# Weight products of a mixing block moved from the block into the last group of an attention loop

**Trace summary.** How to read it: one execution, slowest core, us unless ns; L and a number is a source line. 1 busy time by engine, 2 the same in 40 slices (tenths; PEclk the granted TensorE clock), 3 DMA queues, 4 the chain that set the end, 5 groups by cost and what they waited for, 6 DMA issues and landing times.

```text
span 1007.0 us, 15376 instructions
## 1 busy us (share of the span) xinstructions
PE 911.6 (91%) x6060; PEld 541.9 (54%) x6060; DVE 604.2 (60%) x1073; ACT 479.5 (48%) x951; POOL 105.7 (11%) x118
## 2 busy tenths in 40 slices
PE   6778899999999999999988899498999989988788
PEld 2344444444555555555444677354875854555656
DVE  5658587777875448888823686847414127188240
ACT  2322466777775557777787433223413110676111
POOL 3311011111000000000000100101000007155000
PEclk9989999999999999999999899678999989999889
DMA  9663843543422122223332500716508250000000
GB/s 358 167 203 126 251 117 101 152 138 115 131 64 75 32 54 64 74 64 113 121 121 96 213 1 1 251 42 217 222 26 321 93 167 1 1 1 2 0 1 21
DMA packets 66372, 108.68 MB, mean 108 GB/s; under 512 B 6902, under 2 KB 40438, under 8 KB 64374
## 3 DMA queue, kind: packets, MB, share of 16 engines
q1 hardware_dynamic: 64092, 100.35, 31.7%
q10 hardware_dynamic: 2208, 7.34, 1.8%
HBM read 93.77 MB, written 13.89 MB: 107 GB/s over the span
## 4 chain that ended last, share of the span: by engine, by line
PE 78%; DVE 8%; ACT 6%; issue 3%; DMA 3%; SPq 1%; POOL 0%; ACTq 0%; DVEq 0%
PE psum L1759 13%; PE psum L1741 10%; PE psum L1712 9%; PE psum L2116 6%; PE psum L2087 5%; PE psum L1876 5%; PE psum L1696 4%; PE psum L2179 4%; PE psum L1686 4%; PE psum L1889 3%; ACT arena L734 3%; DVE arena L1071 2%; DMA arena<-wvT 2%; PE psum L2227 2%; PE psum L2315 1%
## 5 line engine op out<-in xcount | busy, mean ns | idle before, releaser
L1071 DVE TENSOR_REDUCE arena<-psum 128x1 f32<-128x1024 f32 x256 | 300.6, 1219 | 111.3 <-PE psum L1712 111.2
L734 ACT ACTIVATE arena<-psum 128x512 f32<-128x512 f32 x512 | 264.5, 605 | 62.1 <-PE psum L1741 61.0
L1712 PE MATMUL psum<-arena 96*128 96x512 bf16 x512 | 151.5, 381 | 20.1 <-DVE arena L1071 11.3
L1741 PE MATMUL psum<-arena 99*128 99x256 bf16 x1024 | 160.2, 274 | 8.9 <-ACT arena L734 4.8
L1741 PEld LDWEIGHTS psum<-arena 99*128 99x128 bf16 x1024 | 79.5, 97 | 107.0 <-ACT arena L734 50.2
L1759 PE MATMUL psum<-arena 128*32 128x256 f32 x2048 | 136.8, 385 | 0.0
L1759 PEld LDWEIGHTS psum<-arena 128*32 128x32 f32 x2048 | 53.5, 109 | 75.4 <-ACT arena L734 36.9
L1686 PE MATMUL psum<-arena 128*128 128x512 f32 x128 | 65.0, 637 | 8.8 <-DMA arena<-ctxT 5.5
L1712 PEld LDWEIGHTS psum<-arena 96*128 96x128 bf16 x512 | 48.7, 98 | 38.9 <-DVE arena L1071 20.1
L627 POOL TENSOR_TENSOR arena<-arena 128x512 bf16<-128x512 f32 x34 | 41.6, 1223 | 206.7 <-DVE arena L1057 196.0
L1696 PE MATMUL psum<-arena 128*128 128x256 f32 x256 | 62.1, 387 | 0.0
(11 more groups left out here) (241 smaller groups left out, 972.9 us busy)
## 6 DMA issues: line engine op xcount, KB each, us to landing
arena<-kparts SPq DMA_DIRECT2D x192, 128.0 KB, 3.0
kparts<-arena SPq DMA_DIRECT2D x32, 384.0 KB, 3.3
arena<-ctxT SPq DMA_DIRECT2D x18, 512.0 KB, 5.4
arena<-ctx SPq DMA_DIRECT2D x2, 4096.0 KB, 15.3
arena<-mask SPq DMA_DIRECT2D x8, 1024.0 KB, 5.2
arena<-mask ACTq DMA_DIRECT2D x4, 1024.0 KB, 10.5
arena<-ctxT SPq DMA_DIRECT2D x1, 4096.0 KB, 14.1
arena<-ctxT SPq DMA_DIRECT2D x4, 1024.0 KB, 8.2
```

Source lines behind the costliest of these rows:

```text
L734: nc.scalar.activation(PR[step % 4][:, pair * CH:(pair + 1) * CH], ring_bank(slot), ACT.Exp)\
L1071: nc.vector.tensor_reduce(MX[g % 2][:, col:col + 1], unit_banks(n).rearrange("p b n -> p (b n)"), AX.X, ALU.max).then_inc(s_maxed, 1)
L1712: last = nc.tensor.matmul(out, q, KST[g % 2][0:ROWS, j, at], start=True, stop=not masked, skip_group_check=True)
L1741: last = nc.tensor.matmul(ring_heads(slot)[:, u, :], KST[gg % 2][0:KROWS, j, kc * P:(kc + 1) * P], QST[0:KROWS, G * g + j, b * S:(b + 1) * S],
```

**Starting point.**

| what | value |
|---|---|
| median of 3 runs | 1009.53 us (1006.78 to 1012.37) |
| the profiled execution: time, span | 1008.83 us, 1007.0 us |
| busy TensorE, VectorE, ScalarE, GpSimd | 911.6, 604.2, 479.5, 105.7 us |
| TensorE busy in 510 to 550 us (the last group) | 35.64 of 40 us, granted clock 1.00 |
| TensorE busy in 560 to 630 us (mixing block) | 65.11 of 70 us, granted clock 0.84 in the first 10 us, then 0.99 to 1.00 |
| TensorE busy in 640 to 660 us | 13.00 of 20 us, granted clock 0.50 |

**Task.**

```python
def _L0_attn_ref(x, norm_w, in_w, ...):      # DI = 512, DS = 16
    ...
    gate, val = (h[..., :DI], h[..., DI:])
    gate = jax.nn.sigmoid(gate)
    a = _dwconv(val, dwa_k, dwa_b, 1, 2)
    a = jnp.einsum('bld,ds->bls', a, A)
    a = jnp.einsum('bls,sd->bld', a, Bm)
    b = _dwconv(val, sym_k, sym_b, K_SYM // 2, K_SYM // 2)
    b = jax.nn.silu(b)
    b = _linear(b, pw_w, pw_b)
    a = _linear(a, ha_w, ha_b)
    b = _linear(b, hb_w, hb_b)
    y = jnp.concatenate([a, b], axis=-1)
    y = _linear(y, fuse_w, fuse_b)
    y = gate * y
    y = _linear(y, out_w, out_b)
    return residual + y
```

**Modification.** The products of weights and the bias columns leave mix() for a new function, called at the end of each of the 16 turns of the loop's last group: one product of the 16 for WHBPW in each turn, those for WHABM in turns 8 to 11, the bias columns in turns 12 to 14. VectorE copies them out of PSUM where ScalarE did. The weights they need are loaded earlier, to places of their own. In mix() the first branch of both sequences stands ahead of the second branch of the first sequence, on TensorE and, with its copies, on ScalarE.

```diff
@@ -224,8 +224,8 @@
 
         WIN = f32(16384, 2048).rearrange("p (c f) -> p c f", c=CT)
         WPW = f32(18432, 2048).rearrange("p (t f) -> p t f", t=IT)
-        WHA = f32(20480, 1024).rearrange("p (t f) -> p t f", t=IT)
-        WHB = f32(21504, 1024).rearrange("p (t f) -> p t f", t=IT)
+        WHA = f32(55168, 1024).rearrange("p (t f) -> p t f", t=IT)
+        WHB = f32(53120, 1024).rearrange("p (t f) -> p t f", t=IT)
         WFU = f32(22528, 2048).rearrange("p (t f) -> p t f", t=IT)
 
         W1RAW = f32(20480, 2048)
@@ -242,9 +242,9 @@
         CB = f32(33856, 2048).rearrange("p (m n) -> p m n", m=IT)
         SB = f32(35904, 2048).rearrange("p (m n) -> p m n", m=IT)
 
-        WHABM = f32(40512, 256)
-        WHBPW = f32(37952, 1024).rearrange("p (m f) -> p m f", m=IT)
-        HBBIAS = f32(40768, 2)
+        WHABM = f32(56192, 256)
+        WHBPW = f32(54144, 1024).rearrange("p (m f) -> p m f", m=IT)
+        HBBIAS = f32(56448, 2)
         AS = f32(40000, 512)
         YC = f32(31808, 2048).rearrange("p (m n) -> p m n", m=IT)
         YG = CB
@@ -394,7 +394,7 @@
             w_summed w_total w_quantised
             b_out x_ready
             c_in c_in_copied c_a_weights c_conv_b c_sigmoid c_silu c_a c_a_copied
-            c_habm c_habm_copied c_ha c_ha_copied c_hbpw c_hbpw_copied c_hb c_hb_copied c_fuse c_gated c_out
+            c_habm c_ha c_ha_copied c_hbpw c_folded c_hb c_hb_copied c_fuse c_gated c_out
             d_quant d_turned d_turned_copied d_up d_hidden d_gelu d_means d_centred d_gained d_quant2 d_turned2
             d_turned2_copied d_down
             e_q e_q_copied e_qc e_qc_copied e_cq e_cq_copied e_scores e_masked e_bias e_exp
@@ -546,16 +546,16 @@
             load(W2RAW.rearrange("p (c f) -> p c f", c=FT), by_part("w2T"), "raw_loaded")
             for copy in range(2):
                 load(BMT[:, :, copy * DS:(copy + 1) * DS], by_part("BmT"), "bm_loaded")
+            for dst, name in ((WPW, "wpw"), (WHB, "whbT"), (WHA, "whaT")):
+                load(dst, by_part(name), "bm_loaded")
             load(WIN, by_part("winT"), "mix_loaded")
-            load(WPW, by_part("wpw"), "mix_loaded")
 
             sp.wait_ge(pv_done, 7 * KC)
             load(WO, by_part("woT"), "rows_loaded")
             load(WOUT, by_part("woutT"), "rows_loaded")
             load(ROWS_T, t["rows"][:, 0:N_FFN_ROWS].broadcast_to((P, N_FFN_ROWS)), "rows_loaded")
             sp.wait_ge(on["w_quantised"], 6)
-            for dst, name in ((WHA, "whaT"), (WHB, "whbT"), (WFU, "wfuT")):
-                load(dst, by_part(name), "mix_loaded")
+            load(WFU, by_part("wfuT"), "mix_loaded")
 
             sp.wait_ge(pv_done, 8 * KC)
             load(CTXT[0], by_part_of(t["ctxT"][0]), "ctxt_loaded0")
@@ -634,17 +634,18 @@
                         pool.wait_ge(q_split, 4 * (f + 1))
                         low_part(query_piece(f))
 
+            pool.wait_ge(pv_done, (NG - 1) * KC)
+            nc.gpsimd.memset(ABIAS, 0.0).then_inc(on["c_a_weights"], 1)
             pool.wait_ge(pv_done, NG * KC)
 
             nc.gpsimd.memset(VAL[:, :, :, 0:4], 0.0).then_inc(on["c_a_weights"], 1)
             nc.gpsimd.memset(VAL[:, :, :, S + 4:PAD], 0.0).then_inc(on["c_a_weights"], 1)
-            pool.wait_ge(on["c_a_weights"], 2)
+            pool.wait_ge(on["c_a_weights"], 3)
 
 
             nc.gpsimd.memset(AWK, 0.0).then_inc(on["c_a_weights"], 1)
-            nc.gpsimd.memset(ABIAS, 0.0).then_inc(on["c_a_weights"], 1)
             pool.wait_ge(on["c_a_weights"], 4)
-            pool.wait_ge(on["bm_loaded"], 48)
+            pool.wait_ge(on["bm_loaded"], 96)
             for m in range(IT):
                 for k in range(TAPS_A):
                     nc.gpsimd.tensor_scalar(AWK[:, m, k, 0:DS], AW[:, m, :], col("dwa_k", TAPS_A * m + k), None,
@@ -803,9 +804,7 @@
             root()
             root()
             copy_turned(HTC, "norm_w")
-            act.wait_ge(on["c_habm"], 1)
-            signal(nc.scalar.activation(WHABM, psum[:, 4, 0:256], ACT.Copy), "c_habm_copied")
-            act.wait_ge(on["c_a_weights"], 2)
+            act.wait_ge(on["c_a_weights"], 3)
             def copy_in(b, first=0, last=8):
                 for j in range(first, last):
                     act.wait_ge(on["c_in"], 8 * b + j + 1)
@@ -821,12 +820,6 @@
                     act.wait_ge(on["c_conv_b"], 2 * TAPS_B * (2 * b + pair) + 2 * (TAPS_B - 1) + m % 2 + 1)
                     signal(nc.scalar.activation(SB[:, m, batch(b)], CB[:, m, batch(b)], ACT.Sigmoid), "c_sigmoid")
 
-            def copy_hbpw(pair):
-                act.wait_ge(on["c_hbpw"], 2 * pair + 2)
-                for m in (2 * pair, 2 * pair + 1):
-                    signal(nc.scalar.activation(WHBPW[:, m, :], psum[:, 2 + pair, m % 2 * 256:(m % 2 + 1) * 256],
-                                                ACT.Copy), "c_hbpw_copied")
-
             def copy_hb(b):
                 for m in range(2):
                     act.wait_ge(on["c_hb"], 2 * b + m + 1)
@@ -834,7 +827,7 @@
                                                 bias=HBBIAS[:, m:m + 1]), "c_hb_copied")
 
             def copy_a(b):
-                act.wait_ge(on["c_a"], 2 + b)
+                act.wait_ge(on["c_a"], 1 + b)
                 signal(nc.scalar.activation(AS[:, batch(b)], psum[:, 0, 0:S], ACT.Identity, bias=ABIAS), "c_a_copied")
 
             def copy_ha(b):
@@ -847,24 +840,15 @@
             copy_in(1, 0, 4)
             sigmoids(0, 0)
             copy_in(1, 4, 8)
-            copy_hbpw(0)
-            copy_hbpw(1)
-            act.wait_ge(on["c_hbpw"], IT + 1)
-            for m in range(2):
-                signal(nc.scalar.activation(HBBIAS[:, m:m + 1], psum[:, 1, 2 + m:3 + m], ACT.Identity,
-                                            bias=col("hb_b", m)), "c_hbpw_copied")
-            sigmoids(0, 1)
-            act.wait_ge(on["c_hbpw_copied"], IT + 2)
-            copy_hb(0)
-            act.wait_ge(on["c_a"], 1)
-            signal(nc.scalar.activation(ABIAS[0:DS, :], psum[0:DS, 1, 0:1], ACT.Copy), "c_a_copied")
-            act.wait_ge(on["c_a_copied"], 1)
+            act.wait_ge(on["c_folded"], 5)
             copy_a(0)
             copy_ha(0)
+            copy_a(1)
+            sigmoids(0, 1)
+            copy_ha(1)
+            copy_hb(0)
             sigmoids(1, 0)
-            copy_a(1)
             sigmoids(1, 1)
-            copy_ha(1)
             root(0, 2)
             copy_hb(1)
 
@@ -1140,6 +1124,20 @@
                     nc.vector.tensor_scalar(w, w, ROUND, 1.0, ALU.subtract, ALU.min).then_inc(signal, 1)
                     dve.wait_ge(signal, 3 * n + 2)
                     nc.vector.tensor_scalar(flat, w, -1.0, None, ALU.max).then_inc(signal, 1)
+
+            def copy_folded_weights():
+                folded = on["c_folded"]
+                for pair in range(2):
+                    dve.wait_ge(on["c_hbpw"], pair + 1)
+                    nc.vector.tensor_copy(WHBPW[:, 2 * pair:2 * pair + 2, :].rearrange("p m f -> p (m f)"),
+                                          psum[:, 2 + pair, :]).then_inc(folded, 1)
+                    if pair == 0:
+                        dve.wait_ge(on["c_habm"], 1)
+                        nc.vector.tensor_copy(WHABM, psum[:, 1, 0:256]).then_inc(folded, 1)
+                        nc.vector.tensor_tensor(HBBIAS, psum[:, 1, 256:258], COLT[:, COL_AT["hb_b"]:COL_AT["hb_b"] + 2],
+                                                ALU.add).then_inc(folded, 1)
+                        dve.wait_ge(on["c_a_weights"], 1)
+                        nc.vector.tensor_copy(ABIAS[0:DS, :], psum[0:DS, 1, 258:259]).then_inc(folded, 1)
 
 
             n = 0
@@ -1180,6 +1178,7 @@
                         split_keys(1, *keys_at(*before))
                 if gg == GROUPS - 1 and k == 5:
                     quantise_weights()
+                    copy_folded_weights()
             normalise(NG - 1)
 
 
@@ -1770,6 +1769,32 @@
                                                IDENT)
                 last.then_inc(ring_filled, 1)
 
+            def fold_weights(m):
+
+                out, k = divmod(m, IT)
+                if m == 0:
+                    pe.wait_ge(on["bm_loaded"], 96)
+                    pe.wait_ge(s_maxed, GROUPS * UNITS)
+                last = nc.tensor.matmul(psum[:, 2 + out // 2, out % 2 * 256:(out % 2 + 1) * 256],
+                                        WPW[:, k, out * P:(out + 1) * P], WHB[:, k, :], start=(k == 0),
+                                        stop=(k == IT - 1), skip_group_check=True)
+                if m % 8 == 7:
+                    last.then_inc(on["c_hbpw"], 1)
+                if out == 2:
+                    for g in range(4):
+                        nc.tensor.matmul(psum[32 * g:32 * g + 32, 1, 0:256], BMT[:, k, :], WHA[:, k, :],
+                                         start=(k == 0), stop=(k == IT - 1), tile_position=(0, 32 * g),
+                                         skip_group_check=True)
```

(58 more changed lines are left out.)

**Estimate beforehand.** The loop turn was taken as a serial cycle through TensorE and ScalarE, with VectorE becoming the mixing block's limit. 11.5 us added less 7.7 returned gives 3.8 us more: 1013.5 us, range 1007 to 1021.

**Effect.** Change in run time: +0.69%.

| | before | after |
|---|---|---|
| median, 19 runs each | 1009.53 us | 1016.17 us |
| ratio | | 1.0069, 95% interval 1.0054 to 1.0084 |
| span of the profiled execution | 1007.0 us | 1011.9 us |
| busy TensorE, VectorE, ScalarE, GpSimd | 911.6, 604.2, 479.5, 105.7 us | 913.0, 606.3, 478.0, 106.2 us |

The kernel became 6.6 us slower. Four marks cut the two traces into stages: the last turned maxima (the start of TensorE's last turning of row maxima, 508.12 us before and 506.26 us after), the load that the end of the loop releases (SyncE), the load that the last fusing product of the mixing block releases, and the store of the output.

What follows compares the result with a forecast made beforehand.

Steps and rivals of the forecast that it cites:

- the three outcomes: Whole kernel against the one before: faster 0.10, within half a per cent 0.50, slower 0.40.
- That nothing would be absorbed: Attention loop's last group: work appended to a turn delays the next first score product, so all 11.5 us are paid.
- The price of the work in the loop: Last group: 7.5 us weight products, 1.93 first-branch products, 1.84 bias columns, about 0.3 a third column product; together 11.5 us.
- What the block gives back: Mixing block: about 7.7 us, from VectorE's convolutions ending earlier and the second sequence's first branch moving.
- VectorE's convolutions were to end 3.5 us earlier: Mixing block: VectorE becomes the limit; its 4.24 us wait for the second sigmoid pair shrinks to about 0.8 us.
- The second sequence's first branch, some 4 us: Mixing block: this work, some 4 us, no longer lies between the gates and the first output product.
- the products for the first branch return nothing: Mixing block: their 1.93 us stood in the normalisation's shadow, so removing them gives no time back.
- named as a risk: Mixing block: TensorE holes of about 3 us before input products and gates may leave some products at half speed; unsized.

**Why the prediction was right in its direction and too small in its size.**

The prediction was 1013.5 us, 4.0 us more than before, range 1007 to 1021; measured were 1016.17 us, 6.6 us more. The range holds the time and the sign is right, but the likeliest of the three outcomes was named as "within half a per cent", and it came out slower by 0.69%.

**The main cause.** The weight products cost more in the attention loop than they return to the mixing block. Put at the end of each turn of the last group, they lengthen that group from 43.75 to 57.09 us, by 13.3 us; the mixing block gets 5.9 us shorter. With the products left out of the loop, and all else of the change kept, the kernel took 1003.86 us and the group 44.66 us: the loss is the products, not the earlier weight loads and not VectorE's copies.

**That nothing would be absorbed: right, and shown.** TensorE was idle for a tenth of the loop, yet a turn grew from 2.41 to 2.93 us for a product priced at 0.47 us, with ScalarE's idle time growing from 0.34 to 0.87 us. The prediction's reason was that the turn is a chain: first score product, ScalarE's first exponential, ring bank free, fourth score product, value products, next turn's first score product. What stands at its end delays everything. With the same products moved into the wait ahead of the fourth score product, a plain turn was 2.42 us again, the group took 48.60 us, and the kernel 1006.82 us, ratio 0.9971 (0.9952 to 0.9989) to the kernel before. So the idle time could be used, but only where it stands in the chain. There it held more than the 0.25 us that are drawn: by the starts of the instructions the room is 0.41 us.

**The price of the work in the loop: mis-sized, 11.5 us for 13.3 us.** This is the first of the two terms that were wrong in size; the other is the clock, below. It was summed from durations in long uninterrupted runs of one kind. Cut into single products between other work, each of the 16 costs 0.52 us and not 0.47 (8.3 us for 7.5), the products for the first branch 0.67 us in each of four turns (2.7 us for 1.9: 3.60 - 2.93), the two bias columns 0.81 us each (1.6 us for 1.8: 3.74 - 2.93). The last column product adds some 0.4 us, for 0.3. This makes 13.0 of the 13.3 us. The 0.47 us were high already for a run at full clock, as the 96 instructions behind them (22.41 us) begin in a stretch with the granted clock at 0.50: the 32 that left this run made it 6.81 us shorter (22.41 to 15.60), 0.43 us a product.

**What the block gives back: right before the clock, 7.6 us for 7.7.** The first output product starts 36.85 us behind the first input product, where it was 44.49 us. The prediction named two parts. VectorE's convolutions were to end 3.5 us earlier; its wait for the second pair of sigmoids shrank from 4.24 to 1.32 us (0.8 was forecast), and the gates behind the convolutions start 3.3 us earlier and end 3.6 us earlier. The second sequence's first branch, some 4 us, was to lie no longer between the gates and the first output product; from the gates' end to that product it took 4.06 us before and 0.05 us after. That the products for the first branch return nothing, since they stood in the normalisation's shadow, was right too: from the end of the loop to the first input product it took 15.37 us before (551.87 to 567.24) and 15.38 us after (563.35 to 578.73).

The new order of the branches is not worth the 4 us of its part, though, since it costs VectorE something: with the old order put back and the products left in the loop, VectorE didn't wait for the second pair of sigmoids and started the gates 1.5 us earlier than in the changed kernel. The first output product started 2.1 us later, at full clock, and the kernel took 1014.19 us, ratio 1.0058 (1.0034 to 1.0082), not distinguishable from the whole change (1.0069, 1.0054 to 1.0084). So 5.5 of the 7.6 us come with the products that left, and 2.1 us with the order.

**The clock: named as a risk, left out of the sum.** The prediction pointed to a hole near 631 us in the trace before (it lies at 633 to 640 us), with the granted clock at 0.50 behind it, and feared holes of about 3 us ahead of the input products and of the gates. VectorE now sets the pace, TensorE waits 1.57 us for the gates, and behind this hole the granted clock was 0.50: the first output product took 5.41 us for 3.72, which costs 1.7 of the 7.6 us. This is the second term: the block gives back 5.9 us net, not 7.7. With three products that nobody reads in the hole it took 3.72 us again, and the kernel 1009.63 us, ratio 0.9996 (0.9973 to 1.0019). The other hole that was feared, ahead of the input products, grew from 0.93 to 2.79 us and cost nothing that shows: their first instructions ran at the lower clock before as well (0.50 in 568 to 570 us).

**The sum from the traces:** 13.3 - 7.6 + 1.7 = 7.4 us; the remaining 0.8 us to the 6.6 us of the medians is within what the other stages and the executions vary by (-1.9 us ahead of the last group, -0.7 us behind the block in this pair of traces).

**What stays open:** the kernel with the filled hole gained 4.4 us more behind the block, in work that the extra products don't touch. The granted clock was higher there (0.74 for 0.50 in 655 to 665 us). As an estimate, TensorE's busy time times the missing share of the clock is 3.8 us smaller in the first 86 to 89 us behind the block, where 3.65 of the 4.4 us were gained. So the clock accounts for most of the gain, by size, but why it came back earlier is not shown. Nor is the hole alone enough to lower the clock: with the products left out of the loop the same hole of 1.57 us was followed by a product at full speed (3.72 us). There the clock had been low for longer before, and the input products took 17.04 us and not 15.60; whether the two belong together is not shown.

**What to carry to other kernels.**

An engine's idle share says that there is room, not where: follow one turn of the loop as a chain, and put added work into the wait itself, ahead of the instruction that waits. At the end of the turn each product cost 0.52 us, in the wait of 0.25 us it cost 0.01 us. Read the room from the starts of the instructions, not from the drawn idle time (0.41 us for 0.25 here). And when work leaves a dense stretch of TensorE, look for the hole that opens in its place, since a slower clock behind it can take back part of the gain (here 1.7 of 7.6 us).

**What the runs showed of the hardware that was not expected.**

- A wait drawn as 0.25 us held a product that took 0.43 us from its start to the next start, with only 0.02 us of delay. The end of a matmul is drawn 0.27 us behind its start, while the next of its kind starts 0.11 us behind it, so a drawn end covers the beginning of the wait. By the starts the room is 0.41 us.
- Products that nobody reads can make a kernel faster: 1.56 us of them brought the time from 1016.17 to 1009.63 us (ratios to the kernel before 1.0069 and 0.9996, intervals apart).
- The same hole of 1.57 us was followed by the clock at 0.50 in two kernels (the changed one, and the one with the products in the ring wait: 5.41 us for the first output product in both) and at 1.00 in a third (without the products, 3.72 us). The Trainium skill ("TensorE: Matmul & The Clock Gate", the part on the clock gate) says that the number of slow matmuls at a kernel's start changes from run to run with where the hardware's monitor stands. These holes lie far behind the start, so the traces don't test that sentence; what they show is that the hole alone does not fix what the clock does.
